# A non-local block's normalization: the mean from column sums, the squares on ScalarE, and other places for the last image's rows

## The edit

- The mean of z: the sum of z over channels and pixels is the sum, over the rows of y, of the column sums of Wz times the row sums of y. The column sums are made once, in the first image, from Wz loaded once more (`column_sums`). The row sums of y come out of `u_to_w`, which becomes a scalar_tensor_tensor with a sum (`accum_out`). `mean_sum` multiplies and sums them, and a matmul by ones, behind the third chunk of the next t (in the last image inside its second z stage), sums over the partitions.
- The variance: bn_stats and bn_aggr are gone. ScalarE takes the square of (z minus mean) of each tile with a sum (`squares`, 16 per image); VectorE adds up the 17 columns (`square_sum`). The matmul of the squares moves from behind the fifth to behind the sixth chunk of t.
- `scale` waits for the scale factor alone, `finish` for the shift.
- Rows 0 to 3 of the last image's z go to a buffer in the memory of t's weights. The last four rows of the image before it, which VectorE scaled in one go ahead of the reads of z, are now scaled and finished one behind each z stage.

```diff
-            def t_group(b, h, use, stat_bank=None):
+            def t_group(b, h, use, squares_bank=None, mean_bank=None):
...
-                    if stat_bank is not None and k == 2:
-                        stat_means(b - 1, stat_bank)
-                    if stat_bank is not None and k == 4:
-                        stat_squares(b - 1, stat_bank)
+                    if squares_bank is not None and k == 5:
+                        stat_squares(b - 1, squares_bank)
+                    if mean_bank is not None and k == 2:
+                        stat_mean(b - 1, mean_bank)
...
+                    if last and j == 2 and k == 0:
+                        stat_mean(b, banks[odd][0])
...
+            def squares(b, j, tiles=range(SET)):
+                half = 0 if j in (2, 5) else 1
+                for i in tiles:
+                    m = i if j in (2, 6) else SET + i
+                    act.wait_ge(z_read, z_read_at(b, j) + i + 1)
...
+                    nc.scalar.activation(squared[:, :], z_row(b, m)[:, half * HALF:(half + 1) * HALF], ACT.Square,
+                                         bias=st[:, 1:2],
+                                         accum_out=square_part[:, 8 * half + m:8 * half + m + 1]).then_inc(z_squared, 1)
...
+                if not first:
+                    squares(b - 1, 6)
                 split_x(b, 1, 2)
...
+                    if last:
+                        finish(b - 1, j + 1, j + 2)
+                    if j in (5, 6):
+                        squares(b, 2, (2 * j - 10, 2 * j - 9))
                 if not last:
                     y_split(b + 1, 0, 1 - odd)
+                squares(b, 4)
+                squares(b, 5)
...
-                    nc.vector.tensor_tensor(w, banks[(odd, 1 - odd)[h]][i][:, :], w, ALU.mult).then_inc(w_ready, 1)
+                    nc.vector.scalar_tensor_tensor(out=w, in0=banks[(odd, 1 - odd)[h]][i][:, :], scalar=1.0, in1=w,
+                                                   op0=ALU.mult, op1=ALU.mult,
+                                                   accum_out=y_sum_part[:, KY * h + i:KY * h + i + 1]).then_inc(w_ready, 1)
...
+            def mean_sum(b):
+                dve.wait_ge(w_ready, SET * (2 * b + 2))
...
+                nc.vector.scalar_tensor_tensor(out=y_weighted[:, :], in0=y_sum_part[:, :], scalar=1.0,
+                                               in1=wz_colsum[:, :], op0=ALU.mult, op1=ALU.mult,
+                                               accum_out=st[:, 0:1]).then_inc(mean_step, 1)
...
+                split_stat(b, 0, st[:, 2:3])
...
+            def square_sum(b):
+                dve.wait_ge(z_squared, SQUARES * b + SQUARES)
+                nc.vector.tensor_reduce(st[:, 3:4], square_part[:, :], AX.X, ALU.add).then_inc(var_summed, 1)
+                dve.wait_ge(var_summed, b + 1)
+                split_stat(b, 1, st[:, 3:4])
...
-                        dve.wait_ge(ab_ready, b + 1)
+                        dve.wait_ge(a_ready, b + 1)
...
-                    z_stats(b - 1, 5)
-                    z_stats(b - 1, 6)
-                    image_stats(b - 1)
...
                 if last:
                     for k in range(KZ):
                         y_split(b, 2, k, odd)
+                    mean_sum(b)
...
+                    mean_done(b, odd)
...
-                    scale(b - 1, 4, MZ)
...
                     read_z(b, j - 1, 3, odd)
+                    if last and j > 2:
+                        scale(b - 1, j + 1, j + 2)
...
-                    if j in (4, 5):
-                        z_stats(b, 2, (2 * j - 8, 2 * j - 7))
-                    if j == 6:
-                        z_stats(b, 4)
-                        if last:
-                            z_stats(b, 5)
```

More of the change, by code:

```diff
@@ L114, in rbf_nonlocal_block @@
         s2_raw, s4_raw = sums_b[:, 0:KB, :], sums_b[:, KB:KX, :]
+        with nc.sbuf_tensor("z_last", [P, SET, HW], FP32) as z_last:
+            pass
         w_hi = sb("w_hi", [P, SLICES, 2 * CP], FP32R)
@@ L140, in rbf_nonlocal_block @@
         coef = sb("coef", [P, NB, 3])
-        ones = sb("ones", [P, P])
+        with nc.sbuf_tensor("ones", [P, P], FP32) as ones:
+            pass
+        squared = sb("squared", [P, HALF])
         ones_r = sb("ones_r", [P, P], FP32R)
@@ L145, in rbf_nonlocal_block @@
         z_bias = sb("z_bias", [P, MZ])
-        stats = sb("stats", [P, MZ * NH, 6])
-        mean_var = sb("mean_var", [P, 2])
+        y_sum_part = sb("y_sum_part", [P, NH * KY])
+        y_weighted = sb("y_weighted", [P, NH * KY])
+        wz_colsum = sb("wz_colsum", [P, NH * KY])
+        wz_total = sb("wz_total", [P, 1])
+        square_part = sb("square_part", [P, MZ * NH + 1])
         st = sb("st", [P, 8])
@@ L213, in rbf_nonlocal_block @@
         z_bias_ready = sem("z_bias_ready")
-        z_stat = sem("z_stat")
-        mv_ready = sem("mv_ready")
+        colsum_ready = sem("colsum_ready")
+        colsum_step = sem("colsum_step")
+        wzt_landed = sem("wzt_landed")
+        mean_step = sem("mean_step")
+        z_squared = sem("z_squared")
+        var_summed = sem("var_summed")
         st_step = sem("st_step")
@@ L223, in rbf_nonlocal_block @@
         ab_ready = sem("ab_ready")
+        a_ready = sem("a_ready")
         fin_scaled = sem("fin_scaled")
@@ L232, in rbf_nonlocal_block, with z_row @@
         sp_waited = sem("sp_waited")
+        def z_row(b, m):
+            return z_last[:, m, :] if isinstance(b, int) and b == NB - 1 and m < SET else z_sb[:, m, :]
         block = ctx.enter_context(nc.Block())
         LAST = NB - 1
-        ST_STEPS = 5
+        ST_STEPS = 2
+        SQUARES = MZ * NH
+        COUNT = CIN * HW
         @block.sync
@@ L319, in body @@
                 first = isinstance(b, int) and b == 0
+                if first:
+                    sp.wait_ge(rowsum_ready, 1)
+                    for i, buf in enumerate((fin_0, fin_1)):
+                        sp.dma_start(buf[:, :, :], wzt_v[:, 2 * i:2 * i + 2, :]).then_inc(wzt_landed, 16)
                 for q in range(3):
                     load_x(b + 1, 0, q)
-                if first:
-                    sp.wait_ge(rowsum_ready, 1)
-                else:
+                if not first:
                     load_res(b - 1, NFIN)
@@ L332, in body @@
                 load_x(b + 1, 1, 1)
+                if first:
+                    sp.wait_ge(colsum_ready, 1)
                 for n in range(NFIN):
@@ L404, in pg_image, with stat_mean @@
                     stage(b, j, odd)
-            def stat_means(b, bank):
+            def stat_mean(b, bank):
                 pe.wait_ge(ones_ready, 1)
+                pe.wait_ge(z1_copied, SET * b + 1)
                 pe.wait_ge(st_lo_ready, 2 * b + 1)
@@ L483, in z_stage @@
                             pe.wait_ge(z1_copied, SET * b + i + 1)
+                            if i == 0:
+                                pe.wait_ge(st_step, ST_STEPS * b + 1)
                         elif k == 0 and j == 2:
@@ L509, in body @@
                 if not last:
-                    t_group(b + 1, 0, banks[1 - odd])
+                    t_group(b + 1, 0, banks[1 - odd], None, banks[odd][0])
                 for j in z_order(b)[1:]:
@@ L521, in _ @@
             body(LAST, 1, last=True)
-            stat_means(LAST, banks[0][0])
             stat_squares(LAST, banks[0][0])
@@ L683, in copy_z1 @@
                     nc.scalar.copy(z_sb[:, SET + i, 0:HALF], banks[odd][i][:, :]).then_inc(z1_copied, 1)
+            def squares(b, j, tiles=range(SET)):
[3 more added lines that the diff above has]
+                    act.wait_ge(z_read, z_read_at(b, j) + i + 1)
+                    if j == 2 and i == 0:
+                        act.wait_ge(st_step, ST_STEPS * b + 1)
+                        if not (isinstance(b, int) and b == 0):
+                            act.wait_ge(var_summed, b)
+                    done = SQUARES * b + SET * (2, 4, 5, 6).index(j) + i
+                    if not (isinstance(done, int) and done == 0):
+                        act.wait_ge(z_squared, done)
+                    nc.scalar.activation(squared[:, :], z_row(b, m)[:, half * HALF:(half + 1) * HALF], ACT.Square,
+                                         bias=st[:, 1:2],
+                                         accum_out=square_part[:, 8 * half + m:8 * half + m + 1]).then_inc(z_squared, 1)
             def finish(b, n0, n1):
@@ L692, in finish @@
                     act.wait_ge(fin_scaled, MZ * b + n + 1)
+                    act.wait_ge(ab_ready, b + 1)
                     nc.scalar.activation(row, row, ACT.Identity,
@@ L758, in body @@
                     y_split(b, 3, odd)
-                    finish(b - 1, 4, MZ)
                 else:
@@ L787, in _ @@
             body(LAST, 1, last=True)
+            squares(LAST, 6)
             finish(LAST, 0, MZ)
@@ L964, in read_z @@
                 p1 = z_sb[:, SET + i, 0:HALF]
-                dst = {1: z_sb[:, i, HALF:HW], 2: z_sb[:, i, 0:HALF], 3: z_sb[:, SET + i, HALF:HW],
```

(60 more changed lines are left out.)

## What the kernel has to compute

```python
# x: (16, 1024, 32, 32) fp32; Wt, Wp, Wg: (512, 1024); Wz: (1024, 512)
t = einsum('oc,bchw->bohw', Wt, x);  p = einsum(.., Wp, x);  g = einsum(.., Wg, x)
# rbf kernel of order 2: att[b,k] = alpha_k * sum_n(p**k * g);  y = sum_k att[b,k] * alpha_k * t**k
y = _rbf_kernel(t, p, g)
z = einsum('oc,bchw->bohw', Wz, y)
mu = mean(z, axis=(1, 2, 3), keepdims=True)            # one mean per image
var = mean((z - mu) ** 2, axis=(1, 2, 3), keepdims=True)
out = (z - mu) * rsqrt(var + 1e-5) * gn_w + gn_b + x   # gn_w, gn_b per channel
```

## The kernel as it stood

| | before |
|---|---|
| median of 3 runs | 2588.25 us (2587.09 to 2589.66) |
| profiled execution | 2589.54 us, its span 2587.3 us |
| TensorE busy | 2545.1 us (98%) |
| VectorE busy | 1936.3 us (75%) |
| ScalarE busy | 876.3 us (34%) |
| `finish`, ACT L693, 128x1024 | mean of one 1153 ns |
| plain copy on ScalarE, ACT L673, 128x512 | mean of one 621 ns |
| granted TensorE clock, mean | 0.995 |

### One profiled run, no edit

The page is one execution under the profiler, slowest core; times in us unless marked ns, Lnnn a source line. Parts: engine busy times, 40 slices in busy tenths (PEclk is TensorE's granted clock), DMA queues, the critical chain, the costliest instruction groups (busy, mean ns, idle before and its releaser), DMA issues. The chain is left out here.

```text
span 2587.3 us, 34410 instructions
## 1 busy us (share of the span) xinstructions
PE 2545.1 (98%) x11170; PEld 2094.0 (81%) x11170; DVE 1936.3 (75%) x2896; ACT 876.3 (34%) x1295; POOL 625.5 (24%) x447
## 2 busy tenths in 40 slices
PE   8999999999999999999999999999999999999995
PEld 6888888888888888888888888888888888888884
DVE  8876677777667777666867778877887777877787
ACT  4322222222222222222424433344334433344333
POOL 2442234333223333223102210222102221122201
PEclk9999999999999999999999999999999999999997
DMA  3211211111211111111425533454335544355334
GB/s 133 79 49 66 66 49 65 49 49 49 65 63 51 51 47 48 65 65 49 147 74 187 179 131 123 153 195 159 134 118 174 189 144 136 128 182 182 134 139 163
DMA packets 111340, 279.81 MB, mean 108 GB/s; under 512 B 7840, under 2 KB 7840, under 8 KB 111264
## 3 DMA queue, kind: packets, MB, share of 16 engines
q1 hardware_dynamic: 93984, 216.04, 25.3%
q10 hardware_dynamic: 17280, 62.92, 6.0%
HBM read 211.82 MB, written 67.11 MB: 108 GB/s over the span
## 5 line engine op out<-in xcount | busy, mean ns | idle before, releaser
L810 DVE TENSOR_TENSOR split_b<-flat_t,split_b 128x512 fp32r<-128x512 f32 x448 | 407.4, 917 | 331.7 <-ACT split_b L556 331.7
L1243 POOL TENSOR_TENSOR flat_t<-flat_t 128x512 f32<-128x512 f32 x248 | 404.2, 1651 | 780.4 <-DVE split_b L810 742.9
L556 ACT CAST split_b<-flat_t 128x512 fp32r<-128x512 f32 x448 | 279.1, 623 | 867.8 <-PE bank_b L368 428.1
L366 PE MATMUL bank_a<-split_b,split_a 128*128 128x512 f32 x768 | 301.0, 392 | 8.0 <-DVE split_b L810 7.3
L366 PE MATMUL bank_b<-split_b,split_a 128*128 128x512 f32 x768 | 300.4, 391 | 3.8 <-DVE split_a L797 3.2
L367 PE MATMUL bank_a<-split_b,split_a 128*128 128x512 f32 x768 | 299.7, 390 | 0.0
L368 PE MATMUL bank_a<-split_b,split_a 128*128 128x512 f32 x768 | 299.5, 390 | 0.0
L367 PE MATMUL bank_b<-split_b,split_a 128*128 128x512 f32 x768 | 298.9, 389 | 0.0
L368 PE MATMUL bank_b<-split_b,split_a 128*128 128x512 f32 x768 | 298.8, 389 | 0.0
L1271 POOL TENSOR_TENSOR y_raw<-y_raw 128x512 f32<-128x512 f32 x120 | 191.7, 1627 | 321.7 <-DVE y_raw L945 245.4
L633 ACT CAST x_hi<-x_raw 128x1024 fp32r<-128x1024 f32 x128 | 135.0, 1055 | 335.6 <-PE bank_a L368 179.4
(11 more groups left out here) (127 smaller groups left out, 4924.5 us busy)
## 6 DMA issues: line engine op xcount, KB each, us to landing
x_raw<-in_x_dram SPq DMA_DIRECT2D x132, 512.0 KB, 4.0
flat_t<-in_x_dram SPq DMA_DIRECT2D x61, 1024.0 KB, 5.0
fin<-in_x_dram SPq DMA_DIRECT2D x120, 512.0 KB, 5.1
out_dram<-fin ACTq DMA_DIRECT2D x116, 512.0 KB, 4.2
flat_t<-in_x_dram SPq DMA_DIRECT2D x4, 512.0 KB, 9.1
flat_t<-in_wpg_t_dram SPq DMA_DIRECT2D x4, 512.0 KB, 9.9
z_sb<-in_wt_t_dram SPq DMA_DIRECT2D x4, 512.0 KB, 5.1
z_sb<-in_wz_t_dram SPq DMA_DIRECT2D x4, 512.0 KB, 6.7
```

The lines of the kernel that those rows point to most:

```text
L366: nc.tensor.matmul(bank, hi_w, hi_x, start=first, stop=False, skip_group_check=resumed)
L556: nc.scalar.copy(b_hi[:, k, :], flat_t[:, 4 * B_FROM[j] + k, :]).then_inc(b_hi_ready, 1)
L810: nc.vector.tensor_tensor(b_lo[:, k, :], flat_t[:, 4 * B_FROM[j] + k, :], b_hi[:, k, :].bitcast(FP32), ALU.subtract).then_inc(b_lo_ready, 1)
L1243: nc.gpsimd.tensor_tensor(d, i0, i1, op).then_inc(b_summed, 1)
```

## Timing with the edit

Change in run time: +1.5%.

The changed kernel takes 2625.95 us (2625.32 to 2627.29, 4 runs) against 2587.80 us of the kernel before beside it: a ratio of 1.0147 with a 95% interval of 1.0129 to 1.0165, 1.5% slower. The spans of the profiled executions are 2623.8 and 2587.3 us, 36.5 us apart.

What follows compares the result with a forecast made beforehand. The prediction took TensorE to bound the second phase. From 2588.25 us it took 8.5 for the tail and 2 for the last image, and added 3 for later bank release: about 2580 us, range 2573 to 2588.

Steps and rivals of the forecast that it cites:

- Taking the statistics off VectorE buys nothing in images 0 to 14: Images 0 to 14: TensorE bounds the second phase, so the 16 bn_stats per image leaving VectorE gain nothing there.
- The scalings, finishes and u free the banks about 2 us later: Second phase: scalings start at about 2512, not 2510.0, so t's banks come free about 2 us later.
- With 1.5 us of slack, the loss is up to 0.5 us in each of 14 images, 3 us in all: t's banks: an estimated 1.5 us before TensorE wants them, so a cost of 3 us over 14 images.
- The opposite case: t's banks: smaller slack, TensorE stalls some 1.2 us per image, 17 us against 10.5, 2595 us; chance of slower 0.1.
- Spreading the rows takes the cause of the 3.3 us wait away: 2 us gained in the last image: Last image: TensorE's 3.3 us wait behind four scalings and the half clock after it go, 2 us net gain.
- The tail gets 8 to 9 us shorter: Tail: earlier end of the statistics, and about 3 us of steps in place of 5.7, take 8 to 9 us off.
- The 6 us of earlier statistics: Tail: without VectorE's statistics, reads follow as TensorE delivers, and the last square ends 6 us before the old last statistic.
- end near 2561: Tail: four reads and the last square, at about 0.7 us each after 2556.7, were to end near 2561.

## Afterwards

### Why the prediction was wrong

The forecast was 2580 us, a gain of 8; the kernel takes 2625.95 us against 2587.80. The main cause of the loss is the place of one tiny matmul. The squares are summed over the partitions behind the sixth and not the fifth chunk of t, 2.7 us later in TensorE's order. The scalings, finishes and products that free t's PSUM banks hang on that sum, so TensorE waits for a bank in each of 14 images. With that matmul alone put back, the changed kernel took 2595.3 us and its middle image 82.0 us rather than 83.9; with that matmul alone moved in the old kernel, this one took 2631.3 us. The squares' load on ScalarE is not the cause: with squares of 64 in place of 512 columns a middle image still took 83.9 us.

- **"Taking the statistics off VectorE buys nothing in images 0 to 14"**: right. VectorE's work fell by 125 us and no middle image got shorter; with the squares' matmul and the last rows put back in the changed kernel it takes 82.03 us, and 82.02 before.
- **"The scalings, finishes and u free the banks about 2 us later"**: right in six of the 14 images. The matmul moved by 2.7 us, the scaling that no longer waits for the shift gave back about 0.7, and the first product came about 2.0 us later. In six others it gave back about 0.4 us and the product came about 2.3 us later; in the first and the last it gave back nothing and the product came 3.0 us later.
- **"With 1.5 us of slack, the loss is up to 0.5 us in each of 14 images, 3 us in all"**: this step failed, on the slack. It was an estimate, with no row that shows a bank's release beside the matmul that wants the bank. Read there, in the old kernel, the first product ends 1.0 us before TensorE wants the bank in one image and 0.6 us before it in the next, where ScalarE starts u 0.4 us later; 1.5 us is the slack of one image of the 14. A delay of 2.0 us against 1.0, of 2.3 against 0.6, and of 3.0 against 1.4 and 1.5 in the first and the last image gives about the waits that were measured, six of 0.9 and eight of 1.5 to 1.6 us. With the smaller delays behind them an image costs 1.9 us: 26.7 us in all and not 3. The opposite case had been named with this mechanism, at 1.2 us an image and 2595 us; that too was short.
- **"Spreading the rows takes the cause of the 3.3 us wait away: 2 us gained in the last image"**: wrong in sign. The last image got 11.2 us longer, 8.7 us of it by scaling and finishing the last four rows of the image before one behind each z stage. The 3.3 us wait did go, but the rows' finishes on ScalarE now wait for scalings that stand behind eight reads of z, and y's high halves, GpSimd's low halves and TensorE wait behind the finishes, 3.9 and 4.1 us, with TensorE's clock near half (0.57 of full in a stretch of 8 us) around the first of the two. With these rows scaled and finished together again, and nothing else changed, the kernel took 2614.1 us, 11.9 less. Moving work out of one queue's way was counted, and what a second queue then waits for was not. The rest, a wait of 4.2 us for y's low halves where the old kernel had 0.6, is mostly the late matmul again: with it put back the wait is 1.5 us. Of the 0.9 us still left, 0.4 us is the first finish, which waits for a shift that GpSimd makes more slowly than before.
- **"The tail gets 8 to 9 us shorter"**: right in direction, too large; it got 1.8 us shorter. The steps behind the last statistic did shrink as forecast: the scaling started 2.5 us behind the sum's start and not 5.7 us behind the last statistic. The 6 us of earlier statistics did not come: from the start of the last z matmul to the sum it is 6.1 us, where the old kernel took 6.0 to the end of its last statistic. The last z matmul starts at 2560.9 us in the old kernel, so the last square could not end near 2561, and ScalarE needs 0.91 us for each square and still has twelve to do when VectorE reads the first of the last four tiles. And 1.3 us were lost behind the first scaling. The first finish waits for the shift and starts 2.6 and not 1.3 us behind it. The finishes then follow each other faster, every 1.04 and not every 1.20 us, but the eight stores land 1.28 us apart on average in both kernels, with all DMA engines busy (at 406 and 407 GB/s), so the end stays as late as the first of them. With squares of 64 columns, which leave part of the variance out, the tail is 6.3 us shorter than before, and with the four rows scaled together again 4.6 us.

With both the squares' matmul and these rows put back, the rest of the change is worth 4.2 us (ratio 0.9985, interval 0.9976 to 0.9995): nearly all of it the tail.

### What to carry to other kernels

A reduction across partitions that goes through TensorE sits in TensorE's order, and what it feeds can be the release of that engine's own buffers. Before moving it, follow the chain from it to the next bank that TensorE wants, and read the slack at that very matmul, in each of the variants of the loop body: here 0.4 to 1.5 us stood against a step of 2.7 us, fourteen times. When work is spread over a queue to let something pass, ask on every other engine what waits in order behind its counterpart.

### What the runs showed of the hardware that had not been expected

**A small step of GpSimd that starts beside a scaling of VectorE ends only when the scaling does.** The change lets the scaling start while GpSimd still makes the shift. GpSimd's addition of 128x8, in all 16 images (duration in ns as least, median and most), before and after:

```profile
L1239 POOL TENSOR_TENSOR shift_b<-shift_t,gnb x16: 199/200/200, 1361.7 to 2572.4; 128x8 f32<-128x8 f32 x16
```

```profile
L1299 POOL TENSOR_TENSOR shift_b<-shift_t,gnb x16: 969/973/1018, 1365.7 to 2609.4; 128x8 f32<-128x8 f32 x16
```

One of the sixteen, with the scaling beside it:

```profile
2203.79 1.28 DVE L1118 SCALAR_TENSOR_TENSOR fin<-z_sb,scale_a,fin 128x1024 f32<-128x1024 f32 x1 [1.37 <-POOL scale_a L1293]
2204.16 0.97 POOL L1299 TENSOR_TENSOR shift_b<-shift_t,gnb 128x8 f32<-128x8 f32 x1 [0.18 <-POOL shift_t L1295]
```

In all sixteen the addition ends 0.06 us behind the end of the scaling during which it started. The multiplication ahead of it does the same in four images, the last among them: it starts 0.06 us ahead of the scaling, ends 0.06 us behind its end and takes 1.40 us instead of 0.35. In the tail the first finish therefore started 2.6 us behind its scaling and not 1.3, and the end of the kernel came that much later. The scaling itself took its usual 1.28 us. It also goes the other way: `mean_sum`'s product of 128x8 on VectorE took 0.16 us in the last image, with GpSimd idle, and 1.25 us in the 15 others, where GpSimd was adding parts of y and one of its additions ended within 0.1 us of the product's end. The Trainium skill, SBUF — State Buffer, in the section on who interferes with whom, says that a VectorE instruction with two inputs in SBUF contends with a GpSimd instruction that reads SBUF, since its second input comes through the read port that the two engines share. The scaling has two such inputs, and this case's 200 against 973 ns agrees.

**A wait of TensorE can cost twice.** Behind waits of 0.9 and 1.6 us the granted clock stayed at full speed. In the old kernel with the later matmul, whose waits were 1.8 us on average and 2.2 at the longest, it fell to the lower level (1.2 GHz) for 3.4 us in five of the fourteen middle images, each time at a wait of 2.0 to 2.2 us, and such an image took 85.9 to 86.1 us where one with the same wait and no fall took 84.8. In the last image of the changed kernel it fell during or behind each of the three waits of 3.9 to 4.2 us. The Trainium skill, TensorE: Matmul & The Clock Gate, in its section on HAM oscillation, says that a kernel that waits between bursts of matmuls can be put back to the half rate again and again; the old kernel with the later matmul agrees, with the five falls and 0.63 as the mean of a stretch of 4 us around the first of them.

What is not settled: why ScalarE starts u 0.7 us later in every other image of the changed kernel (0.4 us in the old one), which makes the waits 1.6 us there and 0.9 us in those between.
